# Two h buffers in a gated recurrence: the norms of a token block are issued between the gates of the next

## The chip, the cores and the metric

The kernel runs on the eight cores of one Trainium2 chip. Each core takes one of eight batch elements and works for itself. The metric is the device time in microseconds (us) of the slowest core.

## The reference

A network of two layers on x of 8 x 2048 x 1024 (batch, tokens, features):

```
# layer 0
x = x + attn0(layernorm(x))     # minimal gated recurrence
x = x + ffn0(layernorm(x))      # fake-quantised 4096-wide FFN with LoRA
# layer 1
x = x + attn1(layernorm(x))     # RWKV attention
x = x + tanh(layernorm(x) @ W1 @ A1 @ A2 + bias)

def attn0(x):
    z = sigmoid(x @ Wz + bz); v = x @ Wh + bh
    g = v + 0.5 if v >= 0 else sigmoid(v)
    h[n] = (1 - z[n]) * h[n-1] + z[n] * g[n]      # over the 2048 tokens
    return (h - mean(h)) / sqrt(var(h) + 1e-5) * gamma + beta + x

def fake_quant(w):              # one scale for the whole matrix
    s = max(abs(w)) / 127
    return clip(round(w / s), -128, 127) * s
ffn0: gelu(x @ (fake_quant(W_fc) + LoRA).T + b) @ (fake_quant(W_proj) + LoRA).T + b
```

The recurrence is written with logarithms and a cumulative log-sum-exp in the source; the kernel computes the same h with a scan. The scale of a quantised matrix is known only when all of its 4096 x 1024 elements have been read.

## The kernel before

Features lie on the 128 partitions in eight chunks (KT = 8), tokens along the row; the 2048 tokens of a core are four blocks t of N = 512. Block t of x lies in X[t] (float32, 16 KB a partition) and its normalised bf16 copy in XB[t]. All instructions of an engine run in the order of the program; what one engine waits for from another is a semaphore, named in the code by a token (`need` waits, `done` gives one). Banks of PSUM go round by eight, one 128 x 512 result each.

**Recurrence of layer 0.** For block t, `gates(t, m)` does output chunk m: TensorE multiplies XB[t] by a column strip of Wz and one of Wh (eight matmuls each, L463 and L467), ACT takes two sigmoids (L472, L475), DVE two elementwise steps (L477, L480) and the scan over 512 tokens (L483) into chunk m of one buffer H, with the last column of the block before as start (CAR, copied by L495). After the eight gates come the statistics of h: `stat_one` makes a bf16 copy and a square on ACT (L247, L249), and TensorE sums both over features against a matrix of ones (L258, L259). `rows` turns the sums into a mean row and a row of 1/sqrt(var + eps) (ACT L267, L268, DVE L271, ACT L274, L276). Then follows, for block t+1, the first layernorm: statistics, rows and `ln1_norm` on POOL (L443, L447, and L451, which adds the normalised copy to x), and for block t `layer0`: h minus mean (L500), times the row (L502), scale and shift on ACT (L510), addition to x (L513), statistics of the sum x1, rows, the normalised copy of x1 for the FFN (L522, L524), and a bias on x (L527).

**Work in between.** In blocks 0 and 1 two `comp_step` calls follow each gate: 32 groups of eight matmuls (L408, evicted by L412) that multiply out the three matrices of the last product of the network. A list `fill_list` holds the FFN weights' work in order: 16 reductions for the largest absolute value over chunks of 1 MB of W_fc (`p1_chunk`: a load on SP's queue into one of two buffers, then DVE L295), the scale (`scale_of`: DVE, POOL L305 over partitions, TensorE L308 to spread it, DVE), 8 quantised chunks of 512 KB of W_fc (`quant_chunk`: load, DVE L338, TensorE L343, DVE L346 twice, with two buffers STG), and the same for W_proj. `fill(3)` runs before the first layernorm, and 3 or 4 entries at two places of each `layer0`; what is left runs behind block 3.

**FFN and the rest.** fc(q, t) (L575, gelu on ACT L579) and pr(q, t) (L591, added to X[t] by DVE L595) go over quarters q of the 4096 features and blocks t; the next quarter's weights are quantised between them (`quant_step`). The rest is layer 1.

## Time and profile before

| what | value |
|---|---|
| median of three runs | 1746.6 us (1744.38 to 1754.24) |
| the profiled execution, its time | 1742.8 us |
| its span (the slowest core, 3; cores 1729.6 to 1741.7) | 1741.7 us |
| mean granted clock of TensorE by core | 0.795 to 0.824 |
| busy share of the span: PE, DVE, ACT, POOL | 64%, 53%, 32%, 11% |
| first gate of block 0 / 1 / 2 / 3 | 88.3 / 221.1 / 364.2 / 498.0 us |
| first matmul of pr(0,0) | 699.4 us |

The shares of busy time are averages over very different stages, so the stretches between the marks in the last two lines are read one by one, with the granted clock of each: 1 is the full 2.4 GHz, 0.5 is 1.2 GHz. A line of the trace gives the start, the duration, the engine, the code line and operation, the output and input, and in brackets how long the engine was idle before it and what ended that.

### The profile page before, as it was taken

The page shows a single profiled execution, that of the slowest core. Times are in us where ns is not written, and L with a number is a line of the kernel's source. Part 1 is how long each engine was busy: PE and PEld are TensorE (multiplying, and loading weights), DVE is VectorE, ACT ScalarE, POOL GpSimd, SP SyncE. Part 2 cuts the span into 40 slices and gives each one's busy share as a digit, 9 for nine tenths or more (in the row PEclk, how much of TensorE's full clock was granted, in tenths as well). Part 3 has the DMA queues.
Part 4 walks back from the last instruction along what each step waited for, and adds up shares of the span by engine and source line. Part 5 has one row for each costly group of instructions (what it writes and reads, how often), then busy time and mean ns, then how long its engine had stood idle before and what let it go on. Part 6 is the DMA issues. An engine that isn't in the chain of part 4 may idle for free.

```text
span 1741.7 us, 14727 instructions; the slowest of 8 cores (1729.6 to 1741.7 us)
## 1 busy us (share of the span) xinstructions
PE 1107.9 (64%) x4548; PEld 441.9 (25%) x4548; DVE 928.9 (53%) x1262; ACT 558.7 (32%) x890; POOL 198.2 (11%) x112
## 2 busy tenths in 40 slices
...
GB/s 224 207 29 0 73 73 84 157 73 1 24 97 48 97 217 133 109 49 37 97 61 61 98 67 90 49 49 1 0 1 1 49 1 0 49 1 0 49 1 48
DMA packets 25755, 109.01 MB, mean 63 GB/s; under 512 B 2000, under 2 KB 2128, under 8 KB 23376
## 3 DMA queue, kind: packets, MB, share of 16 engines
...
q14 instruction: 36, 0.29, 0.0%
...
## 4 chain that ended last, share of the span: by engine, by line
PE 42%; DVE 23%; issue 12%; ACT 11%; DMA 9%; POOL 3%; DVEq 0%; SPq 0%; ACTq 0%; POOLq 0%
PE PS L575 13%; PE PS L591 12%; DMA STA<-WFC 3%; DVE XB L643 3%; PE PS L408 3%; ACT SQC L247 3%; PE PS L761 3%; DMA STB<-WFC 2%; ACT SQQ L249 2%; PE PS L797 2%; DVE MX L295 2%; DVE ALF L726 2%; PE PS L258 2%; DMA STB<-WPR 2%; PE PS L463 2%
## 5 line engine op out<-in xcount | busy, mean ns | idle before, releaser
L258 PE MATMUL PS<-SQC,ONES 128*128 128x512 bf16 x160 | 83.6, 523 | 238.5 <-ACT SQQ L249 222.1
L575 PE MATMUL PS<-XB,FCW 128*128 128x512 bf16 x1024 | 226.3, 382 | 1.9 <-DVE PRW L346 1.9
L591 PE MATMUL PS<-HM,PRW 128*128 128x512 bf16 x1024 | 223.9, 379 | 1.1 <-DVE PRW L346 1.1
L579 ACT ACTIVATE HM<-PS,SM,QS 128x512 bf16<-128x512 f32 x128 | 99.8, 780 | 356.6 <-PE PS L575 356.6
L595 DVE SCALAR_TENSOR_TENSOR X<-PS,QS,X 128x512 f32<-128x512 f32 x128 | 93.2, 748 | 159.4 <-PE PS L591 159.3
L575 PEld LDWEIGHTS PS<-XB,FCW 128*128 128x128 bf16 x1024 | 99.9, 98 | 126.7 <-issue 9.7
L591 PEld LDWEIGHTS PS<-HM,PRW 128*128 128x128 bf16 x1024 | 99.5, 98 | 123.8 <-issue 5.4
L463 PE MATMUL PS<-XB,WZB 128*128 128x512 bf16 x256 | 71.9, 432 | 91.7 <-POOL XB L447 68.3
L687 PE MATMUL PS<-XB,WKB 128*128 128x512 bf16 x256 | 67.8, 413 | 95.7 <-DVE XB L643 95.7
L247 ACT ACTIVATE SQC<-X 128x512 bf16<-128x512 f32 x128 | 79.5, 623 | 139.7 <-DVE X L765 66.3
L761 PE MATMUL PS<-XB,WOB 128*128 128x512 bf16 x256 | 64.4, 418 | 74.6 <-POOL XB L751 74.6
L271 DVE TENSOR_TENSOR RS<-PS,RS 128x512 f32<-128x512 f32 x20 | 13.8, 691 | 182.3 <-ACT RS L268 182.3
L703 ACT ACTIVATE EK<-PS,CAR 128x512 f32<-128x512 f32 x32 | 22.0, 689 | 269.7 <-DVE CAR L701 185.7
L258 PEld LDWEIGHTS PS<-SQC,ONES 128*128 128x128 bf16 x160 | 16.3, 102 | 352.9 <-issue 352.4
L751 POOL TENSOR_TENSOR XB<-NUM,DEN 128x512 bf16<-128x512 f32 x32 | 45.8, 1456 | 525.9 <-ACT DEN L749 432.0
L259 PE MATMUL PS<-SQQ,ONES 128*128 128x512 bf16 x160 | 89.0, 556 | 0.0
L295 DVE TENSOR_REDUCE MX<-STB 128x1 f32<-128x2048 f32 x26 | 58.9, 2282 | 31.3 <-DMA STB<-WPR 19.2
L797 PE MATMUL PS<-XB,WCB 128*128 128x512 bf16 x256 | 61.7, 404 | 18.8 <-DVE XB L785 13.5
L477 DVE SCALAR_TENSOR_TENSOR SG<-PS,DR,SG 128x512 f32<-128x512 f32 x32 | 23.6, 739 | 91.6 <-ACT SG L475 91.6
L346 DVE SCALAR_TENSOR_TENSOR FCW<-STG,PS 128x512 bf16<-128x512 f32 x64 | 41.1, 684 | 55.7 <-PE PS L343 51.5
L338 DVE TENSOR_SCALAR STG<-STG,QS 128x1024 f32<-128x1024 f32 x64 | 48.0, 750 | 42.7 <-DMA STG<-WPR 28.6
L249 ACT ACTIVATE SQQ<-X 128x512 bf16<-128x512 f32 x112 | 68.8, 614 | 0.0
(108 smaller groups left out, 1686.5 us busy)
## 6 DMA issues: line engine op xcount, KB each, us to landing
...
WZB<-WZ POOLq DMA_DIRECT2D x1, 2048.0 KB, 30.6
```

The costliest lines, as they stand in the source:

```text
L247: c = S.done(se.activation(SQC[i][:], src, AF.Copy))
L249: q = S.done(se.activation(SQQ[i][:], src, AF.Square))
L258: te.matmul(pb.ap(st.bs), ONES[:], SQC[i][:], start=(kk == 0), stop=(kk == KT - 1))
L259: sq_free[i] = Tq.done(te.matmul(pb.ap(st.bq), ONES[:], SQQ[i][:], start=(kk == 0), stop=(kk == KT - 1)))
L295: r = V.done(ve.tensor_reduce(MX[:, col + c:col + c + 1], s[:], AX.X, OP.max, apply_absolute_value=True))
L463: ins = te.matmul(pb.ap(bz), WZb[:, kk, ms], XB[t][:, kk, :], start=(kk == 0), stop=(kk == KT - 1))
L575: ins = te.matmul(pb.ap(b), FCW[q % 2][:, kk, m * P:(m + 1) * P], XB[t][:, kk, :], start=(kk == 0), stop=(kk == KT - 1))
L579: e = S.done(se.activation(HM[i][:, m, :], pb.ap(b), AF.Gelu, bias=SM[:, 88 + 8 * q + m:89 + 8 * q + m], scale=QS[:, 0:1]))
L591: ins = te.matmul(pb.ap(b), PRW[q % 2][:, kk, m * P:(m + 1) * P], HM[i][:, kk, :], start=(kk == 0), stop=(kk == KT - 1))
L595: x2_tok[t][m] = V.done(ve.scalar_tensor_tensor(X[t][:, m, :], pb.ap(b), QS[:, 4:5], X[t][:, m, :], OP.mult, OP.add))
L761: ins = te.matmul(pb.ap(b), WOb[:, kk, m * P:(m + 1) * P], XB[3][:, kk, :], start=(kk == 0), stop=(kk == KT - 1))
L797: ins = te.matmul(pb.ap(b), WCb[:, kk, m * P:(m + 1) * P], XB[3][:, kk, :], start=(kk == 0), stop=(kk == KT - 1))
```

## The change

- **Two buffers of h.** H becomes H[0] and H[1], used by even and odd blocks; H[1] lies where A2 lay, A2 lies in the place of X[2] until the composition has used it.
- **One program of steps.** `step(t, m)` takes the place of the two loops. `gate_front` (TensorE, ACT) of the next gate is issued ahead of `gate_back` (DVE) of this one. Between them lie pieces of the norms of the block before: row of h and `h_sub` at m = 0, `h_scale` at 1, `h_add` at 2, statistics of x1 at 2 to 4, its row and `x1_sub` at 5, `x1_scale` at 6. Tables say at which step the statistics of the next x, its POOL norm, the composition groups, reductions, quantised chunks and fc groups are issued.
- **Norm rows in PSUM.** The mean and 1/sqrt rows of h and x1 stay in banks 4 to 7; four banks go round for the rest. ACT's scale and shift of h become DVE instructions.
- **Start.** The first norm is done by DVE, not by POOL; Wz and Wh are loaded in halves, and A1, A2, W1 are asked for behind POOL's additions of block 0.
- **Reductions.** 64 chunks of 512 KB in four buffers STX, in the place of XB[2] and XB[3]; two are given up at the norm of block 2, the other two at that of block 3, and two others (TMP, MR) come in block 3. Their loads start when Wh has landed.
- **X2 and X3** are loaded when composition groups 15 and 31 are done; **scale_of** is cut into a front (to TensorE's spreading) and an end that the first quantised chunk issues.
- **FFN.** The 64 matmuls of fc(0,0) stand in step (3,7), those of fc(0,1) in the steps of the last norm; no quantising for q = 1 before pr(0,0).

DVE at the end of block 0, before: the reductions, the copy of the carry and the norm of h stand together behind the rows of two statistics (MX the maxima, STA the chunk buffers, MU and RS rows, H the h of the block, X_43 block 0 of x).

```order
L271 TENSOR_TENSOR RS_103<-PS,RS_103 128x512
L271 TENSOR_TENSOR RS_104<-PS,RS_104 128x512
L295 TENSOR_REDUCE MX<-STA_59 128x1
L295 TENSOR_REDUCE MX<-STA_58 128x1
L295 TENSOR_REDUCE MX<-STA_59 128x1
L495 COPY CAR<-H 128x8
L500 TENSOR_TENSOR H<-H,MU_102 128x2048
L502 TENSOR_TENSOR H<-H,RS_104 128x2048
L500 TENSOR_TENSOR H<-H,MU_102 128x2048
L502 TENSOR_TENSOR H<-H,RS_104 128x2048
L513 TENSOR_TENSOR X_43<-X_43,H 128x2048 x2
L271 TENSOR_TENSOR RS_104<-PS,RS_104 128x512
```

After, from the copy of the carry on (H_69 is the h of block 0, H_70 that of block 1, CG and SG the gates, PS a PSUM bank, STX the chunk buffers, SQT a square row):

```order
L752 COPY CAR<-H_69 128x8
L540 SCALAR_TENSOR_TENSOR SG_89<-PS,DR,SG_89 128x512
L543 SCALAR_TENSOR_TENSOR SG_89<-CG_87,SG_89 128x512
L546 SCALAR_TENSOR_TENSOR H_70<-CG_87,CAR,SG_89 128x512
L310 TENSOR_TENSOR PS<-PS,SQT 128x512
L581 TENSOR_TENSOR H_69<-H_69,PS 128x2048 x2
L347 TENSOR_REDUCE MX<-STX_58 128x1
L347 TENSOR_REDUCE MX<-STX_59 128x1
L347 TENSOR_REDUCE MX<-STX_60 128x1
L540 SCALAR_TENSOR_TENSOR SG_90<-PS,DR,SG_90 128x512
L543 SCALAR_TENSOR_TENSOR SG_90<-CG_88,SG_90 128x512
L546 SCALAR_TENSOR_TENSOR H_70<-CG_88,CAR,SG_90 128x512
```

The subtraction and scaling of block 0's h now stand between the first gates of block 1, and reductions between those.

POOL around the norm of block 2, before: subtraction, product and addition to x go in turn, for each two chunks.

```order
L443 TENSOR_TENSOR TMP<-X_45,MU_101 128x1024
L447 TENSOR_TENSOR XB_49<-TMP,RS_103 128x1024
L451 TENSOR_TENSOR X_45<-X_45,XB_49 128x1024
L443 TENSOR_TENSOR TMP<-X_45,MU_101 128x1024
L447 TENSOR_TENSOR XB_49<-TMP,RS_103 128x1024
L451 TENSOR_TENSOR X_45<-X_45,XB_49 128x1024
L443 TENSOR_TENSOR TMP<-X_45,MU_101 128x1024
L447 TENSOR_TENSOR XB_49<-TMP,RS_103 128x1024
L451 TENSOR_TENSOR X_45<-X_45,XB_49 128x1024
L443 TENSOR_TENSOR TMP<-X_45,MU_101 128x1024
L447 TENSOR_TENSOR XB_49<-TMP,RS_103 128x1024
L451 TENSOR_TENSOR X_45<-X_45,XB_49 128x1024
```

After: the four pairs come first, then the four additions, and behind them the reduction L369 of the scale of W_fc. (X_45, XB_49: block 2.)

```order
L503 TENSOR_TENSOR X_44<-X_44,XB_48 128x1024 x4
L492 TENSOR_TENSOR TMP<-X_45,MU_102 128x1024
L496 TENSOR_TENSOR XB_49<-TMP,RS_104 128x1024
L492 TENSOR_TENSOR TMP<-X_45,MU_102 128x1024
L496 TENSOR_TENSOR XB_49<-TMP,RS_104 128x1024
L492 TENSOR_TENSOR TMP<-X_45,MU_102 128x1024
L496 TENSOR_TENSOR XB_49<-TMP,RS_104 128x1024
L492 TENSOR_TENSOR TMP<-X_45,MU_102 128x1024
L496 TENSOR_TENSOR XB_49<-TMP,RS_104 128x1024
L503 TENSOR_TENSOR X_45<-X_45,XB_49 128x1024 x4
L369 TENSOR_REDUCE MX<-MX 1x1
L58 DMA LOR<-LORI 128x2x2048
```

The additions left the pairs, and the scale's reduction over partitions stands behind all of them.

TensorE around the first gate of block 2, after (L272 and L273 are the statistics, L463 a composition group, here the first four groups of W1, L372 the spreading of the scale, XB_49 block 2):

```order
L272 MATMUL PS<-SQC_106,ONES 128x512
L273 MATMUL PS<-SQQ_109,ONES 128x512
L272 MATMUL PS<-SQC_107,ONES 128x512
L273 MATMUL PS<-SQQ_110,ONES 128x512
L463 MATMUL PS<-PPB,W1B 128x512 x32
L372 MATMUL PS<-MX,ONE_114 128x1
L518 MATMUL PS<-XB_49,WZB 128x512 x8
L523 MATMUL PS<-XB_49,WHB 128x512 x8
L272 MATMUL PS<-SQC_108,ONES 128x512
```

The scale's matmul, which stood behind all gates before, now stands ahead of the first gate of block 2.

TensorE at the end of the recurrence, before (L308 spreads the second scale, L343 the LoRA term of quantised chunks, XB_47 and XB_48 blocks 0 and 1):

```order
L258 MATMUL PS<-SQC_106,ONES 128x512
L259 MATMUL PS<-SQQ_108,ONES 128x512
L308 MATMUL PS<-MX,ONE_110 128x1
L343 MATMUL PS<-LOR 128x512 x16
L575 MATMUL PS<-XB_47,FCW_62 128x512 x64
L343 MATMUL PS<-LOR 128x512 x6
L575 MATMUL PS<-XB_48,FCW_62 128x512 x64
L343 MATMUL PS<-LOR 128x512 x6
L591 MATMUL PS<-HM_70,PRW_64 128x512 x64
```

After (L518 and L523 are the last gate of block 3, L679 the fc groups):

```order
L518 MATMUL PS<-XB_50,WZB 128x512 x8
L523 MATMUL PS<-XB_50,WHB 128x512 x8
L272 MATMUL PS<-SQC_107,ONES 128x512
L273 MATMUL PS<-SQQ_110,ONES 128x512
L679 MATMUL PS<-XB_47,FCW_62 128x512 x64
L272 MATMUL PS<-SQC_108,ONES 128x512
L273 MATMUL PS<-SQQ_111,ONES 128x512
L372 MATMUL PS<-MX,ONE_114 128x1
L679 MATMUL PS<-XB_48,FCW_62 128x512 x16
L272 MATMUL PS<-SQC_106,ONES 128x512
L273 MATMUL PS<-SQQ_109,ONES 128x512
L679 MATMUL PS<-XB_48,FCW_62 128x512 x32
```

All of fc(0,0) now stands behind the last gate's matmuls, ahead of the statistics of the last chunk of h, and fc(0,1) between the statistics of x1.

The diff, cut to its core:

```diff
...
-    A2b = at("A2B", oWB + 16 * KB, [P, KT, D], BF16)
+    A2b = at("A2B", oX + 32 * KB, [P, KT, D], BF16)
...
-    STB = [at("STB%d" % i, oWB + (16 + 8 * i) * KB, [P, 2 * D], F32) for i in range(2)]
+    STX = [at("STX%d" % i, oXB + (16 + 4 * i) * KB, [P, D], F32) for i in range(4)]
...
-    H = at("H", oHB, [P, KT, N], F32)
+    H = [at("H%d" % i, o, [P, KT, N], F32) for i, o in ((0, oHB), (1, oWB + 16 * KB))]
...
-    wz_tok = cast_load("wz", WZb[:], WZ)
-    wh_tok = cast_load("wh", WHb[:], WH)
...
+    wz_tok = []
+    wh_tok = []
+    for h in range(2):
+        hs = slice(h * N, (h + 1) * N)
+        wz_tok.append(cast_load("wz%d" % h, WZb[:, :, hs], WZ[:, :, hs]))
+        wh_tok.append(cast_load("wh%d" % h, WHb[:, :, hs], WH[:, :, hs]))
+    x_in[1, 0] = load("x10", X[1][:, 0:4, :], XT[:, 1, 0:4, :], wz_tok[0])
...
+        st.var = V.done(ve.tensor_sub(pb.ap(st.bq), pb.ap(st.bq), SQT[:]))
+        sqt_free[0] = st.var
...
+        c = S.done(se.activation(pb.ap(st.bq), pb.ap(st.bq), AF.Ln, bias=SM[:, 120:121]))
+        S.need(c)
+        return S.done(se.activation(pb.ap(st.bq), pb.ap(st.bq), AF.Exp, scale=-0.5))
...
+    def p1_load():
+        while p1_bufs and p1_next[0] < len(chunks):
+            name, ap_, tok = p1_bufs.pop(0)
+            w, q, k8 = chunks[p1_next[0]]
+            d = load(name, ap_, (WFC, WPR)[w][q, k8], tok)
+            p1_wait.append((p1_next[0], name, ap_, d))
+            p1_next[0] += 1
+
+    def p1_add(name, ap_, *toks):
+        Y.need(*toks)
+        p1_bufs.append((name, ap_, None))
+        p1_load()
+
+    def p1_reduce():
+        if not p1_wait:
+            return
+        c, name, ap_, d = p1_wait.pop(0)
+        V.need(d, const_tok)
+        col = c % 32
+        r = V.done(ve.tensor_reduce(MX[:, col:col + 1], ap_, AX.X, OP.max, apply_absolute_value=True))
+        p1_last[name] = r
+        if name not in p1_off:
+            p1_bufs.append((name, ap_, r))
+            p1_load()
+        if c == 31:
+            fin_fc()
+        if c == 63:
+            fin_pr()
...
+    def p1_retire(*names):
+
+        p1_off.update(names)
+        while any(w[1] in p1_off for w in p1_wait):
+            p1_reduce()
+        p1_bufs[:] = [b for b in p1_bufs if b[0] not in p1_off]
...
+        return b, t_, qcol
+
+    def scale_end(b, t_, qcol):
         V.need(t_)
...
         if i == 15:
             cp["a_free"] = t_
-            p1["wb"] = t_
+            x_in[2, 0] = load("x20", X[2][:, 0:4, :], XT[:, 2, 0:4, :], t_)
+            x_in[2, 1] = load("x21", X[2][:, 4:8, :], XT[:, 2, 4:8, :])
         if i == 31:
+            x_in[3, 0] = load("x30", X[3][:, 0:4, :], XT[:, 3, 0:4, :], t_)
+            x_in[3, 1] = load("x31", X[3][:, 4:8, :], XT[:, 3, 4:8, :])
...
-            G.need(b)
+        row_free[0] = (b,)
+        for j in range(4):
+            js = slice(2 * j, 2 * j + 2)
+            G.need(xn_tok[t, j])
             y_tok[t, j] = G.done(ge.tensor_add(X[t][:, js, :], X[t][:, js, :], XB[t][:, js, :]))
-        row_free[0] = (b,)
...
+    def gate_front(t, m):
         ms = slice(m * P, (m + 1) * P)
+        Tq.need(wz_tok[m // 4])
         bz = pb.take(Tq)
         for kk in range(KT):
+            Tq.need(xn_tok[t, kk // 2])
...
+    def gate_back(t, m):
+
+        bh, th, c, s = front[t, m]
...
-        cv_free[i] = V.done(ve.tensor_tensor_scan(H[:, m, :], CG[i][:], SG[i][:], init, OP.mult, OP.subtract))
...
-    def layer0(t, sth, sc):
...
-    FILL1 = (3, 3, 4, 4)
-    FILL2 = (3, 3, 4, 4)
-
-    fill(3)
-    rt = ln1_stats(0)
-    ln1_norm(0, rt)
...
+    def h_sub(t):
+        h = H[t % 2]
+        st = sth[t]
+        V.need(st.tok, car_tok[0])
+        for hs in HALF:
+            st.sub = V.done(ve.tensor_sub(h[:, hs, :], h[:, hs, :], bc(pb.ap(st.bs), 4)))
+
+    def h_scale(t, rt):
+        h = H[t % 2]
+        st = sth[t]
+        V.need(st.sub, rt)
         for m in range(KT):
-            sc[m] = gates(t, m)
-            if t < 2:
-                comp_step()
-                comp_step()
+            st.mul = V.done(ve.scalar_tensor_tensor(h[:, m, :], h[:, m, :], SM[:, 16 + m:17 + m],
+                                                    pb.ap(st.bq), OP.mult, OP.mult))
...
+    def h_add(t):
+        h = H[t % 2]
+        V.need(sth[t].mul)
...
+            V.need(y_tok[t, m // 2])
+            x1_tok[t, m] = V.done(ve.scalar_tensor_tensor(X[t][:, m, :], h[:, m, :], SM[:, 24 + m:25 + m],
+                                                          X[t][:, m, :], OP.add, OP.add))
+
+    def x1_sub(t):
+        h = H[t % 2]
+        st = st2[t]
+        V.need(st.tok, x1_tok[t, KT - 1])
+        for hs in HALF:
+            st.sub = V.done(ve.tensor_sub(h[:, hs, :], X[t][:, hs, :], bc(pb.ap(st.bs), 4)))
...
+    def x1_scale(t, rt):
+        h = H[t % 2]
+        st = st2[t]
+        V.need(st.sub, rt)
+        for hs in HALF:
+            xh_tok[t] = V.done(ve.tensor_mul(XB[t][:, hs, :], h[:, hs, :], bc(pb.ap(st.bq), 4)))
...
+    def add_b(t):
+
+        S.need(sub2_tok[t])
+        for m in range(KT):
+            e = S.done(se.activation(X[t][:, m, :], X[t][:, m, :], AF.Identity, bias=SM[:, 32 + m:33 + m]))
...
+    rows_pa(st)
+    V.need(st.tok, x_in[0, 0], x_in[0, 1])
+    for hs in HALF:
+        a = V.done(ve.tensor_sub(H[0][:, hs, :], X[0][:, hs, :], bc(pb.ap(st.bs), 4)))
+    rt = rows_pb(st)
+    V.need(a, rt)
+    for j, hs in enumerate(HALF):
+        b = V.done(ve.tensor_mul(XB[0][:, hs, :], H[0][:, hs, :], bc(pb.ap(st.bq), 4)))
+        xn_tok[0, 2 * j] = xn_tok[0, 2 * j + 1] = b
...
+    a1_tok = cast_load("a1", A1b[:], A1T)
+    a2_tok = cast_load("a2", A2b[:], A2I)
+    w1_tok = cast_load("w1", W1b[:], W1T)
+    Y.need(wh_tok[1])
+    p1_load()
...
+    COMP = {1: (0, 0, 6, 10, 0, 0, 4, 4), 2: (4, 4, 0, 0, 0, 0, 0, 0)}
+    FILL = {0: (0, 0, 1, 1, 1, 1, 2, 2), 1: (3, 2, 3, 6, 6, 0, 2, 2),
...
+    def step(t, m):
+        u = t - 1
+        if t < NT:
+            if m + 1 < KT:
+                gate_front(t, m + 1)
+            elif t + 1 < NT:
+                gate_front(t + 1, 0)
+            gate_back(t, m)
+        for _ in range(FCG.get(t, NONE)[m]):
+            fc_group(*fcg.pop(0))
+
+        if u >= 0:
+            if m == 0:
+                h_stats(u, (7,))
+                rows_pa(sth[u])
+                h_sub(u)
+                rt1["h"] = rows_pb(sth[u])
+            if m == 1:
+                h_scale(u, rt1["h"])
+            if m == 2:
+                h_add(u)
+                x1_stats(u, range(0, 2))
+            if m == 3:
+                x1_stats(u, range(2, 5))
+            if m == 4:
+                x1_stats(u, range(5, 8))
+            if m == 5:
+                rows_pa(st2[u])
+                x1_sub(u)
+                rt1["x"] = rows_pb(st2[u])
+            if m == 6:
+                x1_scale(u, rt1["x"])
+        if t in LN1_AT and m in LN1_AT[t]:
+            ln1_stats(*LN1_AT[t][m])
...
+            if t == 1:
+                p1_retire("stx0", "stx1")
...
+            ln1_norm(t + 1, r)
+        if t < NT and m in HS_AT[t]:
+            h_stats(t, HS_AT[t][m])
+        for _ in range(COMP.get(t, NONE)[m]):
+            comp_step()
+        for _ in range(FILL.get(t, NONE)[m]):
+            p1_reduce()
...
+    gate_front(0, 0)
+    for t in range(NT):
+        for m in range(KT):
+            step(t, m)
+    assert p1_next[0] == 64 and not p1_wait, (p1_next, len(p1_wait))
+    for m in range(KT):
+        step(NT, m)
...
-            fc(q, t)
+            if q > 0 or t >= 2:
...
+            if q == 0 and t == 1:
+                pr(0, 0)
+                quant_step(2)
...
```

## Rows read from the trace of the kernel before

**Rows 1.** Stretches: bounds, length, busy PE PEld DVE ACT POOL (count), PEclk, DMA, GB/s.

```profile
0.00:88.30 88.30, 7.45 (x16) 1.24 (x17) 8.45 (x10) 13.61 (x22) 33.20 (x24) 0.63 1.00 215
88.30:221.10 132.80, 79.94 (x304) 28.63 (x305) 53.96 (x36) 57.07 (x93) 42.87 (x17) 0.72 0.13 32
221.10:364.20 143.10, 77.45 (x306) 29.24 (x305) 71.48 (x44) 64.37 (x106) 41.52 (x17) 0.76 0.29 96
364.20:498.00 133.80, 60.10 (x193) 18.70 (x192) 62.06 (x57) 58.52 (x95) 31.50 (x17) 0.67 0.09 32
498.00:699.38 201.38, 91.20 (x321) 32.22 (x320) 124.42 (x112) 65.84 (x100) 0.31 (x1) 0.65 0.38 128
699.38:1741.70 1042.32, 791.80 (x3413) 331.84 (x3412) 608.53 (x1005) 299.27 (x474) 48.85 (x36) 0.87 0.14 40
```

**Rows 2.** Chain of waits, first 100 us: start, us, what ran.

```profile
3.46 34.55 DMA STA<-WFC
...
40.55 16.95 DMA STA<-WFC
...
59.80 0.69 DVE RS L271
...
62.21 2.35 POOL TMP L443
...
88.30 3.31 PE PS L463 x8
...
93.33 3.45 PE PS L408 x16
```

**Rows 3.** Timeline of DVE in the start (one chunk stands between these).

```profile
38.18 2.29 DVE L295 TENSOR_REDUCE MX<-STA 128x1 f32<-128x2048 f32 x1 [30.70 <-DMA STA<-WFC]
...
57.59 2.29 DVE L295 TENSOR_REDUCE MX<-STA 128x1 f32<-128x2048 f32 x1 [7.09 <-DMA STA<-WFC]
```

**Rows 4.** Timeline of DVE, one gate of block 2.

```profile
397.12 0.73 DVE L477 SCALAR_TENSOR_TENSOR SG<-PS,DR,SG 128x512 f32<-128x512 f32 x1
397.96 0.69 DVE L480 SCALAR_TENSOR_TENSOR SG<-CG,SG 128x512 f32<-128x512 f32 x1
398.76 1.28 DVE L483 TENSOR_TENSOR_SCAN H<-CG,CAR,SG 128x512 f32<-128x512 f32 x1
```

**Rows 5.** Timelines of DVE and POOL in the norms of blocks 1 and 2.

```profile
323.01 2.29 DVE L295 TENSOR_REDUCE MX<-STB 128x1 f32<-128x2048 f32 x1 [3.37 <-DMA STB<-WFC]
324.76 2.12 POOL L451 TENSOR_TENSOR X<-X,XB 128x1024 f32<-128x1024 f32 x1
327.01 4.31 DVE L500 TENSOR_TENSOR H<-H,MU 128x2048 f32<-128x2048 f32 x1
329.32 4.20 POOL L447 TENSOR_TENSOR XB<-TMP,RS 128x1024 bf16<-128x1024 f32 x1
...
466.38 2.29 DVE L500 TENSOR_TENSOR H<-H,MU 128x2048 f32<-128x2048 f32 x1
```

**Rows 6.** Timeline of DVE, quantised chunks of W_proj in two buffers.

```profile
653.76 0.68 DVE L346 SCALAR_TENSOR_TENSOR PRW<-STG,PS 128x512 bf16<-128x512 f32 x1
...
658.38 0.75 DVE L338 TENSOR_SCALAR STG<-STG,QS 128x1024 f32<-128x1024 f32 x1 [1.82 <-DMA STG<-WPR]
```

**Rows 7.** Timeline at the start of pr(0,0), TensorE and DVE.

```profile
699.38 13.99 PE L591 MATMUL PS<-HM,PRW 128*128 128x512 bf16 x64
705.71 3.38 DVE L595 SCALAR_TENSOR_TENSOR X<-PS,QS,X 128x512 f32<-128x512 f32 x5
```

**Rows 8.** Timeline of TensorE at the scale of W_fc.

```profile
459.18 0.55 PE L308 MATMUL PS<-MX,ONE 1*128 1x1 f32 x2 [32.83 <-POOL MX L305]
```

**Rows 9.** DMA issues: transfer, queue, count, KB each, us from issue to landing.

```profile
WHB<-WH POOLq DMA_DIRECT2D x1, 2048.0 KB, 48.7
...
WCD<-WCE SPq DMA_DIRECT2D x1, 2048.0 KB, 8.6
```

**Rows 10.** Timeline of ACT, statistics of h in block 0.

```profile
145.73 0.62 ACT L247 ACTIVATE SQC<-H 128x512 bf16<-128x512 f32 x1
```

More of the change, by code:

```diff
@@ new lines, in build @@
+    p1_bufs = [("stx%d" % i, STX[i][:], None) for i in range(4)]
+    p1_wait = []
+    p1_next = [0]
+    p1_last = {}
+    p1_off = set()
+    chunks = [(w, q, k8) for w in range(2) for q in range(4) for k8 in range(8)]
+    def p1_load():
[5 more added lines that the diff above has]
+            p1_next[0] += 1
@@ L559, in build, with ln1_stats, h_stats @@
-    while fill_list:
-        fill(1)
+    sub2_tok = {}
+    st1 = {}
+    sth = {}
+    st2 = {}
+    x1_tok = {}
+    HALF = (slice(0, 4), slice(4, 8))
+    def ln1_stats(t, kks):
+        if t not in st1:
+            st1[t] = Stats(ctx=0, pair=(t + 1) % 2)
+        for kk in kks:
+            stat_one(st1[t], kk, X[t][:, kk, :], x_in[t, kk // 4])
+    def h_stats(t, kks):
+        if t not in sth:
+            sth[t] = Stats(pair=t % 2)
+        for kk in kks:
+            stat_one(sth[t], kk, H[t % 2][:, kk, :], sc[t, kk])
```

324 lines of the change are left out of this document (162 added, 162 removed).

## The prediction

> **What bounds the kernel now.** I read the table of stretches first, cut at the starts of the four token blocks and of the second FFN product, pr(0,0) [rows 1]. The part that the diff rewrites ends at 699.4 us; in it no engine is busy more than two thirds of a stretch, and the granted clock is 0.63 to 0.76, against 0.87 in the 1042 us behind it, which the change hardly touches. So up to 699.4 the engines wait for each other in turn. The chain of waits says how [rows 2]: gate work cannot start before 88.3, because the first layernorm's variance row (DVE L271) stands behind three abs-max reductions on DVE that wait for 1 MB weight chunks (34.55 and 16.95 us in the chain), and then comes a normalisation on POOL in pieces of 2.3 us. Those chunks arrive every 9.7 us while the weights are also being loaded [rows 3]. Behind the start each block runs its eight gates, then, with TensorE idle, the two norms of h: that is where 132.8, 143.1 and 133.8 us of a block go, of which DVE has 54 to 71 us of work.
>
> **Prices.** A gate costs DVE 0.73 + 0.69 + 1.28, and 2.83 with its gaps [rows 4]; TensorE pays 2 x 1.73 = 3.45 at full clock and twice 3.31 at half [rows 2]. A 2048-wide subtraction or product takes 2.29 [rows 5], so a 1024-wide reduction half of that, 1.2 with its gap (estimate from L295 [rows 3]). A 512-wide instruction that reads PSUM takes 0.68 [rows 7]. One quantised chunk is 0.75 + 2 x 0.68 = 2.1 on DVE [rows 6].
>
> DVE's work up to pr(0,0) is then 32 gates x 2.83 = 91; per block h_sub 4.6, h_scale and h_add (8 x 0.66 each) 10.6, x1_sub and x1_scale 9.2, four times 24.4 = 98, and the first norm 9.2; 64 reductions 77; 16 quantised chunks 34: 309 us. It was 54 to 124 per stretch before, so the work hardly changes; only the order does.
>
> **Start.** The reductions leave the front of DVE and the first norm moves from POOL to DVE. Stats of x end near 20 (the loads of x are first on the queue, and L271 at 59.8 stood only behind the reductions), then 4 x 2.29 and the rows give a first gate at 30. Against 88.3 that is 58 us less. Wz and Wh now come in halves; both whole landed in 48.7 [rows 9], so the first halves of the two, half the bytes, are there for a first gate near 30 (estimate).
>
> **Block 0, 30 to 85.** DVE has 32 us of work, TensorE 28. But the chunk loads now stand behind the last half of Wh, which lands at 43 to 51 (WHB took 48.7 [rows 9]); the eight reductions then get 0.5 MB each 4.85 us, half the old pace [rows 3], while A1, A2 and W1 are cast: 50 + 8 x 4.85 = 89, less the overlap of the first load, 85. This is the chunks' worst pace; the same loads at the other end, 2 to 4 us, would give 70.
>
> **Block 1, 85 to 217.** Steps 0 and 1 are DVE's: gate, h_sub, variance, three reductions 11.7; gate, h_scale, two reductions 10.5; 108. Steps 2 and 3 are TensorE's: two gate fronts and 16 composition groups of 1.73 are 34.6, with stats 40; 148. Here a new wait comes: A2 lies in the place of token block 2, so the load of X2 waits for the last of those groups and brings 8.6 us (price of another 2 MB load [rows 9]); eight reductions' chunks queue behind it on SP (9.6); its statistics are 16 activations of 0.62 [rows 10], the row 3, and x1_sub lies ahead of it on DVE (4.6): norm 2 can start on POOL at 185. POOL then has four pairs of 2.3 and four additions of 2.1 [rows 5], 28 us, and 3 for collisions: 216. The scale of fc (POOL L369) is queued behind all of them, the additions too, and TensorE's L372 waits for it in front of the first gate of block 2; the row of before shows this very wait with 32.83 us of idle TensorE [rows 8]. So 217.
>
> **Block 2, 217 to 337.** TensorE's last 16 groups and gates to 255 (16 x 1.73 + 3 x 3.45); then SP has X3 and the store of WC (8 to 9 us each [rows 9]) ahead of nine reductions that run in two buffers only. What two buffers cost is read from the quantising loop: from a buffer's last use, 654.44, to its next, 658.38, 3.9 us, 4.2 on average [rows 6]; with 1.2 for the reduction a pair every 5.4: 293. Steps 5 to 7 have 32 us of DVE and a collision with POOL's norm 3, 12: 337.
>
> **Block 3, 337 to 421.** Steps 0 to 2, DVE 31 and 5 of waits: 373. In steps 3 to 7 sixteen reductions in pairs: 8 x 5.4 = 43, and 5: 421.
>
> **Tail, to 481.** The last norm: DVE 26; eight quantised chunks 17; two rows of 3 and one set of statistics that nothing covers, 10: 16. fc(0,0) and fc(0,1) (14 us each as the pr product [rows 7]) lie under this on TensorE, which is why moving them costs nothing; without that cover they would be 28. Six chunks that were quantised before pr(0,0) now come behind it, 13 us of DVE beside 28 us of TensorE per block: no cost.
>
> **The sum.** pr(0,0) starts at 481 in place of 699.4, 218 less; the rest stays. The profiled execution took 1742.8 (span 1741.7), so 1524.6; the median of the runs is 3.8 above it: 1528.
>
> **One rule weighed.** The four 2048-wide instructions of a block that now read the row from PSUM have one input in SBUF. Before, with two, L500 took 4.31 beside POOL and 2.29 alone, and POOL's product 4.20; the one-input reduction L295 took 2.29 beside POOL [rows 5]. I take 0 for the collision, by that row; at L500's price the four that meet POOL cost 8 more. The Trainium skill, SBUF — State Buffer, section "Who interferes with whom", says that a DVE instruction with at most one SBUF input does not contend with GpSimd and one with two does, as these rows show. It also speaks against the change: L543, the scan and h_add keep two SBUF inputs and now run beside POOL's norm, where before gates and norms stood apart.
>
> **Rivals.**
> (a) As walked, 1528: 0.60.
> (b) All loads and POOL's norms hide, and DVE's sum decides: 30 + 309 + 46 for the tail's 16 and waits at the two norms = 385, 1432. For it: four buffers, DMA share of 0.09 to 0.29 in the blocks [rows 1]. Against it: two buffers at a time, and X2 that cannot come earlier: 0.12.
> (c) TensorE stays at the lower level, 1.2 GHz, and the fronts and backs, one gate apart in order, do not cover it. 16 gates of blocks 2 and 3 x 3.45 more = 55, half to all of it on the path: 1555 to 1583. For it: the clock was 0.65 to 0.76 wherever TensorE was broken up by waits [rows 1], and block 3 has no composition groups to fill TensorE: 0.20. The Trainium skill, TensorE: Matmul & The Clock Gate, section "HAM oscillation — how this bites in real kernels", says that bursts of matmuls between waits fall back to the lower level each time, so it would make (c) likelier than (a); these rows agree on the level, but the walk is bound by DVE and loads in most places.
> (d) The norm steps still run alone, because each block's first gate waits for the previous block's h through the carry or a buffer: only the start is saved, 1746.6 − 58 = 1688. Against it: in the order the h steps of block t−1 stand between gates of t on DVE: 0.05.
> (e) Slower: every one of the 64 reductions shows its load on DVE. Without reductions the path needs 30 + 232 + 29 of waits = 291, so it loses from (699.4 − 291)/64 = 6.4 us a chunk on. At the 16.95 of a 1 MB load in the chain [rows 2], 8.5 a chunk: 291 + 544 = 835, 1882. The 4.85 loaded and about 2.7 in pairs speak against it: 0.03.
>
> **Numbers.** The likeliest is (a). From (b) only its slower half is in the range, from (c) all: 1465 to 1595. The lower end is the walk with chunk loads at 70 in block 0 (−15), no wait for L369 (−31) and tail waits of 0 (−16); the upper end (c) with the collisions at 8. A measurement of this kernel can tell about 0.5% from no change; faster by more 0.96, within 0.01, slower 0.03.
>
> **What would show it.** First gate near 30; a gap of TensorE ahead of L372 with POOL L503 busy before it; DVE idle ahead of the reductions with DMA STX as releaser in block 0, block 2's steps 3 and 4 and the end of block 3, of 2 to 5 us; pr(0,0) near 481; a rest of 1042 us from there. Gate fronts of 6.9 in blocks 2 and 3 with DVE waiting for ACT would be (c). The number is wrong if the rest grows, for example by places that are swapped for PRW and WC, or if ACT, which gains some 11 table loads, becomes what the gates wait for.

## The result and the profile after

The changed kernel takes 1610.7 us (median) against 1745.5 for the kernel before in the same comparison; the ratio is 0.9216, 95% interval 0.9177 to 0.9254. It is 135 us faster where 218 were forecast, and outside the range of 1465 to 1595. pr(0,0) starts at 559.3 on the profiled core, not at 481. Some executions are disturbed and several per cent longer; the ratios and the times of runs given below leave them out.

The page's span line, and the stretches of core 5, cut at the first gate matmul, at DVE's first step of blocks 1, 2 and 3 (of block 2: TensorE's first gate matmul), at the end of block 3's last step and at pr(0,0); columns as in [rows 1]:

```profile
span 1608.4 us, 14710 instructions; the slowest of 8 cores (1597.1 to 1608.4 us)
0.00:37.64 37.64, 5.88 (x16) 1.64 (x17) 8.17 (x11) 11.38 (x20) 8.02 (x12) 0.95 0.99 189
37.64:104.63 66.99, 50.50 (x182) 18.22 (x183) 45.27 (x36) 32.75 (x54) 43.29 (x19) 0.86 0.96 193
104.63:245.61 140.98, 77.66 (x309) 29.68 (x308) 85.25 (x79) 54.35 (x90) 28.91 (x13) 0.79 0.34 112
245.61:378.12 132.51, 87.25 (x310) 30.21 (x310) 81.77 (x82) 62.38 (x101) 31.18 (x13) 0.82 0.36 109
378.12:473.59 95.47, 58.09 (x180) 19.01 (x179) 70.82 (x77) 38.34 (x59) 0.00 (x0) 0.75 0.35 113
473.59:559.28 85.69, 42.46 (x131) 13.24 (x130) 41.61 (x53) 39.28 (x59) 0.31 (x1) 0.70 0.14 41
559.28:1608.40 1049.12, 798.21 (x3424) 333.54 (x3424) 617.37 (x1016) 309.39 (x490) 48.49 (x36) 0.86 0.15 42
```

DVE is busier per stretch than in [rows 1], but still no engine is busy for much more than three quarters of one. Against the walk, mark by mark:

| mark | forecast | measured | missed in this part |
|---|---|---|---|
| first gate matmul | 30 | 37.6 | 7.6 |
| block 1's first step on DVE | 85 | 104.6 | 12.0 |
| block 2's first gate matmul | 217 | 245.6 | 9.0 |
| block 3's first step on DVE | 337 | 378.1 | 12.5 |
| end of block 3's last step | 421 | 473.6 | 11.5 |
| pr(0,0) | 481 | 559.3 | 25.7 |
| rest of the program | 1042.3 | 1049.1 | 6.8 |

The miss has no single place. What DVE and TensorE waited for between the first gate and the end of block 3, the main lines (us in total, times, longest):

```profile
DVE MX L347 <- DMA STX<-WFC: 39.8, 4, 37.0
DVE PS L310 <- ACT SQT L308: 26.5, 4, 15.0
DVE MX L347 <- DMA STX<-WPR: 20.0, 4, 11.9
```
```profile
PE PS L272 <- ACT SQQ L260: 87.1, 57, 17.0
PE PS L272 <- DVE X L597: 17.5, 1, 17.5
PE PS L372 <- POOL MX L369: 16.4, 1, 16.4
```

Loads cost DVE some 73 us (the 60 shown and 13.6 in block 3's buffers TMP and MR), the walk's kind of wait; but TensorE's largest wait, 87 us in 57 pieces, is for ACT's squares in front of the sums of the statistics, and the walk has a term of that kind only in block 1 (5 us) and in the tail. It shows best in the chain of waits in block 3 (core 5; start, us, what):

```profile
424.26 1.73 PE PS L518 x8
425.99 1.74 PE PS L523 x8
...
427.81 0.69 ACT SG L531
428.50 0.52 ACT SQC L258
...
433.17 0.53 ACT SQQ L260
...
433.84 0.38 PE PS L272
434.21 0.22 PE PS L273
434.43 1.73 PE PS L518 x8
```

From one gate's matmuls to the next's are 10.2 us, and in this ring there is neither DVE nor a load: 3.5 of matmuls, a sigmoid, five copies and five squares of h and x1 on ACT, their sums on TensorE, and only behind them, in TensorE's order, the next gate. The chain of block 0 runs through the same ring from the first gate to block 1, with DVE in it for one row (L285, 0.7 us).

### The profile page after: what moved, and what is told of

Its sections match the earlier page's. It is cut to its first block, busy times and chain, and to the rows that moved or that the text cites. A ratio compares the mean times of both kernels' runs of the same rounds, so it can differ in the third digit from the quotient of the medians.

```text
span 1608.4 us, 14710 instructions; the slowest of 8 cores (1597.1 to 1608.4 us)
## 1 busy us (share of the span) xinstructions
PE 1120.0 (70%) x4548; PEld 445.5 (28%) x4548; DVE 950.3 (59%) x1346; ACT 547.9 (34%) x873; POOL 160.2 (10%) x94
## 3 DMA queue, kind: packets, MB, share of 16 engines
q0 software_dynamic: 8128, 19.92, 7.6%
## 4 chain that ended last, share of the span: by engine, by line
PE 46%; DVE 22%; issue 13%; ACT 12%; DMA 5%; POOL 1%; DVEq 0%; ACTq 0%; SPq 0%; POOLq 0%
PE PS L679 13%; PE PS L779 13%; PE PS L953 4%; ACT SQC L258 3%; ACT SQQ L260 3%; PE PS L523 3%; DVE XB L831 3%; PE PS L518 2%; DVE ALF L918 2%; PE PS L989 2%; PE PS L463 2%; DMA STX<-WPR 2%; PE PS L272 2%; PE PS L410 2%; DMA STX<-WFC 1%
## 5 line engine op out<-in xcount | busy, mean ns | idle before, releaser
L679 PE MATMUL PS<-XB,FCW 128*128 128x512 bf16 x1024 | 231.3, 387 | 13.4 <-DVE SG L540 11.5
L272 PE MATMUL PS<-SQC,ONES 128*128 128x512 bf16 x160 | 77.9, 487 | 208.1 <-ACT SQQ L260 159.0
L679 PEld LDWEIGHTS PS<-XB,FCW 128*128 128x128 bf16 x1024 | 100.9, 99 | 142.0 <-issue 28.1
L779 PEld LDWEIGHTS PS<-HM,PRW 128*128 128x128 bf16 x1024 | 99.8, 98 | 132.6 <-issue 15.1
L272 PEld LDWEIGHTS PS<-SQC,ONES 128*128 128x128 bf16 x160 | 16.1, 101 | 306.6 <-issue 306.1
L943 POOL TENSOR_TENSOR XB<-NUM,DEN 128x512 bf16<-128x512 f32 x32 | 45.5, 1441 | 525.2 <-ACT DEN L941 430.2
L347 DVE TENSOR_REDUCE MX<-STX 128x1 f32<-128x1024 f32 x48 | 56.4, 1206 | 60.1 <-DMA STX<-WFC 39.8
L518 PE MATMUL PS<-XB,WZB 128*128 128x512 bf16 x256 | 79.3, 465 | 9.0 <-DVE XB L637 8.8
L273 PE MATMUL PS<-SQQ,ONES 128*128 128x512 bf16 x160 | 82.0, 512 | 0.0
L523 PE MATMUL PS<-XB,WHB 128*128 128x512 bf16 x256 | 69.0, 418 | 11.7 <-DVE FCW L413 6.2
L260 ACT ACTIVATE SQQ<-X 128x512 bf16<-128x512 f32 x124 | 76.3, 615 | 0.0
L405 DVE TENSOR_SCALAR STG<-STG,QS 128x1024 f32<-128x1024 f32 x64 | 51.5, 804 | 38.4 <-DMA STG<-WPR 25.6
L831 DVE SCALAR_TENSOR_TENSOR XB<-DX,SM,XN 128x512 bf16<-128x512 f32 x96 | 66.4, 746 | 1.3
```

Of the source, the lines that this page charges most:

```text
L260: q = S.done(se.activation(SQQ[i][:], src, AF.Square))
L272: te.matmul(pb.ap(st.bs), ONES[:], SQC[i][:], start=(kk == 0), stop=(kk == KT - 1))
L518: ins = te.matmul(pb.ap(bz), WZb[:, kk, ms], XB[t][:, kk, :], start=(kk == 0), stop=(kk == KT - 1))
L523: ins = te.matmul(pb.ap(bh), WHb[:, kk, ms], XB[t][:, kk, :], start=(kk == 0), stop=(kk == KT - 1))
L679: ins = te.matmul(pb.ap(b), FCW[q % 2][:, kk, m * P:(m + 1) * P], XB[t][:, kk, :], start=(kk == 0), stop=(kk == KT - 1))
L779: ins = te.matmul(pb.ap(b), PRW[q % 2][:, kk, m * P:(m + 1) * P], HM[i][:, kk, :], start=(kk == 0), stop=(kk == KT - 1))
```

## Experiments on single waits

**tail: the norm of block 3 ahead of the fc groups.**

```diff
-    FCG = {3: (0, 0, 0, 0, 0, 0, 0, 8), 4: (2, 2, 2, 1, 1, 0, 0, 0)}
+    FCG = {3: (0, 0, 0, 0, 0, 0, 0, 3), 4: (5, 2, 2, 2, 2, 0, 0, 0)}
...
+        if t == NT:
+            fcs()          # the step's fc groups, now behind its norm work
...
+    add_b(0)
+    add_b(1)               # at the end of the last norm
```

> Only the order at the end of the recurrence is changed: three of fc(0,0)'s eight groups stay ahead, the last chunk's statistics and rows of h come before the other five, the fc groups of the last norm come behind each step's norm work, and the two bias additions on ACT (L623, 8 x 0.6 us each) come at the very end. In the changed kernel DVE waits 23.5 us for the row of h of block 3 (L310 at 497.25, behind SQT on ACT). Theory A (the fc groups, their gelus and the bias additions, moved ahead in order, hold up the last norm): that wait falls below 6, pr(0,0) starts about 20 to 25 us earlier, total about 1588. Rival B (the tail is set by the loads and quantising of W_proj, and by DVE's own work): the wait only moves, under 6 us gained, 1605 or more.

Timeline of DVE on core 5, the changed kernel, and then tail:

```profile
497.25 0.70 DVE L310 TENSOR_TENSOR PS<-PS,SQT 128x512 f32<-128x512 f32 x1 [23.50 <-ACT SQT L308]
```
```profile
480.50 0.70 DVE L310 TENSOR_TENSOR PS<-PS,SQT 128x512 f32<-128x512 f32 x1 [2.94 <-ACT SQT L308]
...
513.24 1.28 DVE L413 SCALAR_TENSOR_TENSOR PRW<-STG,PS 128x512 bf16<-128x512 f32 x2 [15.11 <-PE PS L410]
```

The wait for the row went from 23.5 to 2.9, as A says, but a new one of 15.1 came: the LoRA matmul of the first quantised chunk stands behind the fc groups on TensorE. By the medians of the eight cores pr(0,0) came 17 us earlier (538.3, from 555.6), while the rest behind it grew from 1049.6 to 1053.8; the cause is open. The total is 1601.0, ratio 0.9182 (0.9158 to 0.9207): 9 us gained by the times, 6 by the ratios, whose intervals overlap. Between A and B.

**nofc: the fc products behind the norm again.**

```diff
-    FCG = {3: (0, 0, 0, 0, 0, 0, 0, 8), 4: (2, 2, 2, 1, 1, 0, 0, 0)}
+    FCG = {}
...
-            if q > 0 or t >= 2:
-                fc(q, t)
+            fc(q, t)
```

> Undoes one part of the change: fc(0,0) and fc(0,1) stand behind the last norm again, as before. Theory A (moving them was not free: it put 25 us into the norm): the tail from the last scan to the end of the norm falls from 86 to about 60 us, and 28 us of fc come behind it, so the total stays within 8 us of the changed kernel, 1605 to 1620. Rival B (the move hides 28 us as forecast): 1635 to 1642.

1605.7 us, ratio 0.9211 (0.9193 to 0.9229): undoing this part loses nothing. Timelines of core 5, last step of block 3 and end of the norm on DVE, fc and pr on TensorE:

```profile
454.09 0.74 DVE L540 SCALAR_TENSOR_TENSOR SG<-PS,DR,SG 128x512 f32<-128x512 f32 x1
...
463.93 0.70 DVE L310 TENSOR_TENSOR PS<-PS,SQT 128x512 f32<-128x512 f32 x1 [2.94 <-ACT SQT L308]
...
502.82 4.48 DVE L613 TENSOR_TENSOR XB<-H,PS 128x2048 bf16<-128x2048 f32 x2
```
```profile
508.97 30.18 PE L679 MATMUL PS<-XB,FCW 128*128 128x512 bf16 x128 [5.34 <-DVE PRW L413]
538.99 6.21 PE L779 MATMUL PS<-HM,PRW 128*128 128x512 bf16 x28
```

The norm alone takes 53 us from the last gate step, within the forecast's 60; the products then stand open for 30. Put under the norm, they stretch it: from the last L540 to pr(0,0) are 84.9 us here and 91.6 in the changed kernel. So A: the 28 us that the forecast hid for nothing were paid back within the norm.

**comp: the first sixteen composition groups earlier.**

```diff
-    COMP = {1: (0, 0, 6, 10, 0, 0, 4, 4), 2: (4, 4, 0, 0, 0, 0, 0, 0)}
+    COMP = {0: (0, 0, 0, 0, 0, 1, 1, 2), 1: (6, 6, 0, 0, 0, 0, 4, 4), 2: (4, 4, 0, 0, 0, 0, 0, 0)}
```

> The first sixteen composition groups are moved from steps 2 and 3 of block 1 to the end of block 0 and steps 0 and 1 of block 1, nothing else. In the changed kernel SP waits until 173.8 for group 15 before it loads X2, the reductions' loads queue behind that, and DVE stands 37.0 us (148.4 to 185.5). Theory A (that queue is what sets block 1): group 15 ends near 140, the idle time falls under 12, the first gate of block 2 comes 20 to 28 us earlier than 245.6, total 1585 to 1592. Rival B (the reductions' loads or TensorE take its place): under 8 us gained, 1603 or more.

In the changed kernel DVE's one great gap is this (timeline of DVE, core 5):

```profile
185.46 1.22 DVE L347 TENSOR_REDUCE MX<-STX 128x1 f32<-128x1024 f32 x1 [37.04 <-DMA STX<-WFC]
```

In comp the longest wait for a chunk of W_fc is 3.6 us on core 0 and 11.0 on core 4. DVE's first step of block 2 comes at 226.7 (median of the eight cores; 249.5 in the changed kernel), pr(0,0) at 533 (555.6). The total, slowest core, is 0.9165 of before (0.9064 to 0.9265), by ratio not to be told from no gain: of two runs, the one of 1590.8, with cores granted 0.846 to 0.856, keeps 20 of the 22 us, and that of 1604.8, the profiled one, keeps 6; its cores 4 and 5 were granted 0.833 and 0.837 (see under hardware). A holds for the mechanism; for the total one run lies in A's range and one in B's.

**scale: L372 issued with the first quantised chunk.**

```diff
     def scale_of(qcol):
-        Tq.need(g, const_tok)
-        t_ = Tq.done(te.matmul(..., ONE1[:], MX[0:1, 33:34], ...))
+        return g, qcol      # scale_end issues the matmul
```

> TensorE's matmul that spreads the scale (L372) is issued with the first quantised chunk, three steps later, and no longer ahead of the first gate of block 2. There TensorE waits 16.4 us for POOL, whose product for the gate ends at 236.3 and whose additions end at 244.6. Theory A: the first gate of block 2 starts near 237, 8 us earlier, and all of it stays to the end: about 1603. Rival B: the next waits of block 2 (DVE for the row of h, for loads) take it back: within 3 us of 1611.

Timeline of TensorE at the first gate of block 2:

```profile
234.36 1.01 PE L518 MATMUL PS<-XB,WZB 128*128 128x512 bf16 x2 [4.97 <-POOL XB L496]
```

The wait of 16.4 for the scale is gone, 4.97 for POOL's last product is left, and DVE's first step of block 2 comes at 235 to 242 on the eight cores (244 to 253). By the medians that is 11 us, and 10 of them are still there at pr(0,0) (545.4), as A says; but the rest is 3 us longer (1053.0), and the runs are 1605.3 to 1607.1 against 1609.5 to 1611.1: four us stay in the total, by ratio (0.9213, 0.9179 to 0.9247) not to be told from none.

**whole: Wz and Wh loaded whole.** The two loops of halves are replaced by one cast each.

> Undoes one part: Wz and Wh are each loaded and cast as a whole again, not in halves. In the changed kernel POOL stands 16.4 us in the issue of the fourth half (from 4.4 to 20.8), its squares of x start at 21.7, and the first gate's matmuls at 37.6, where 30 was forecast. Theory A (the issue of the halves holds up POOL): the squares start before 13, and the first gate waits for the whole of Wz, 31 to 34, and its second half for Wh, 45 to 50; so the first gate step comes at 48 to 52 in place of 45, and the total is 0 to 6 longer. Rival B (something else holds POOL, the stats start no earlier): total 5 to 12 longer.

Timeline of POOL in the changed kernel, then POOL and TensorE in whole:

```profile
20.80 0.88 POOL L58 DMA_DIRECT2D WHB<-WH  x1 [16.43 <-issue]
21.70 2.04 POOL L263 TENSOR_TENSOR SQQ<-X 128x512 bf16<-128x512 f32 x2
```
```profile
6.51 2.04 POOL L259 TENSOR_TENSOR SQQ<-X 128x512 bf16<-128x512 f32 x2 [3.27 <-DMA X<-XT]
...
27.59 1.87 PE L514 MATMUL PS<-XB,WZB 128*128 128x512 bf16 x4 [8.48 <-DVE XB L633]
...
43.60 3.57 PE L519 MATMUL PS<-XB,WHB 128*128 128x512 bf16 x8 [11.95 <-DMA WHB<-WH]
```

Without the halves the squares start at 6.5 and the first gate matmul at 27.6, so the forecast's 30 was right for everything but the issue of the casts. But then the gate waits for the whole of Wh, and the first step on DVE comes at 47 to 49 on the eight cores instead of 42.6 to 45.5. 1617.5 us, ratio 0.9264 (0.9213 to 0.9315): the halves are worth keeping, or do no harm. A for the mechanism; the total, 7 us longer, is just above A's range and fits B's too.

## Experiments on what sets the steps

**psum: gate steps write to PSUM.**

```diff
-        g = V.done(ve.scalar_tensor_tensor(SG[i][:], pb.ap(bh), DR[...], SG[i][:], OP.add, OP.max))
-        pb.give(bh, g)
+        g = V.done(ve.scalar_tensor_tensor(pb.ap(bh), pb.ap(bh), DR[...], SG[i][:], OP.add, OP.max))
...
-        u = V.done(ve.scalar_tensor_tensor(SG[i][:], CG[i][:], 1.0, SG[i][:], ...))
+        u = V.done(ve.scalar_tensor_tensor(pb.ap(bh), CG[i][:], 1.0, pb.ap(bh), ...))
```

> The two elementwise steps of a gate (L540, L543) write into the gate's PSUM bank in place of SG, so that L543 and the scan L546 read one operand from SBUF and not two; the bank is given back after the scan. In the changed kernel beside POOL's norms L543 takes up to 2.83 us in place of 0.69 and the scan 3.18 in place of 1.28; the excess over all 32 gates is 24 us, 14 of it in block 0. Theory A (these collisions were the term that the sum priced too low): no gate step is stretched, block 1's first gate step comes at about 92 in place of 104, and the total falls by 12 to 22, 1589 to 1599. Rival B (loads and POOL's norm set the pace there and the stretch lies beside them): the steps get shorter, DVE waits more, the total within 5 of 1611.

Ratio 0.9267 (0.9209 to 0.9325), runs of 1608.8 to 1620.2, median 1616.6: no gain. Block 0 on DVE, the changed kernel's worst pair, and such steps in all4 (below, core 3), which has this edit:

```profile
70.91 2.83 DVE L543 SCALAR_TENSOR_TENSOR SG<-CG,SG 128x512 f32<-128x512 f32 x1
73.85 3.18 DVE L546 TENSOR_TENSOR_SCAN H<-CG,SG 128x512 f32<-128x512 f32 x1
```
```profile
79.91 0.76 DVE L540 SCALAR_TENSOR_TENSOR PS<-PS,DR,SG 128x512 f32<-128x512 f32 x1 [2.97 <-ACT SG L531]
80.78 0.70 DVE L542 SCALAR_TENSOR_TENSOR PS<-CG,PS 128x512 f32<-128x512 f32 x1
81.58 1.22 DVE L545 TENSOR_TENSOR_SCAN H<-CG,PS 128x512 f32<-128x512 f32 x1
```

The stretch is gone and DVE waits 3 us for ACT's sigmoid in its place: B (the median total just misses its 5), and the question became what ACT waits for.

**nored: no reductions and no loads for them.** `p1_load` loads nothing and `p1_reduce` takes no maximum.

> Leaves out the 64 reductions and their 64 loads; the two scales come from a constant. It measures what the reductions cost altogether. In the changed kernel DVE works 77 us on them and waits 74 for their loads up to 559. Theory A (as in the sum: work and waits lie on the path): pr(0,0) starts 110 to 150 us earlier, total 1460 to 1500. Rival B (the chain of norms of each block, with TensorE's and ACT's parts, is what sets the pace, and reductions fill its gaps): 40 to 80 us earlier, 1530 to 1570.

1572.7 us, ratio 0.9004 (0.8958 to 0.9050): 38 us, B, and a little less than B's lower figure. pr(0,0) starts at 519 (median), still 38 behind the walk, with the 64 loads and 77 us of DVE's work taken out; rival (e) of the prediction had put the path without reductions at 291. TensorE's wait for squares stays (core 7, first gate to 430 us):

```profile
PE PS L272 <- ACT SQQ L260: 71.5, 57, 6.1
```

So the path is not the sum of the longest engines, which is how the walk priced it. By medians the 37 us at pr(0,0) are 2 in block 0, 12 in block 1, 9 in block 2 and 17 in block 3, and the tail is 4 longer: the reductions lie in gaps at the start and on the path in block 3.

**all4: tail, comp, scale and psum together.**

> The edits of tail, comp, scale and psum together. Alone, on most cores, tail brought pr(0,0) 11 to 20 us earlier, comp 22 to 28, scale 5 to 15. If they take away different waits (A) they add up: pr(0,0) at 485 to 500, total 1535 to 1555. If each only moves the wait to the next one (B), the sum is little more than the largest, total 1575 to 1590.

Runs of 1556.5 to 1560.8, ratio 0.8923 (0.8866 to 0.8979), pr(0,0) at 487 to 500 on the eight cores. A, though the total is 2 us above its bound by the median: the waits are different ones and add. By the medians at pr(0,0), 17 (tail), 23 (comp) and 10 (scale) make 50, and together they give 62; where the other 12 come from is open.

**lag: the sums of the statistics one gate later.**

```diff
-        te.matmul(pb.ap(st.bs), ONES[:], SQC[i][:], ...)
-        sq_free[i] = Tq.done(te.matmul(pb.ap(st.bq), ONES[:], SQQ[i][:], ...))
+        late.append((st, kk, i, c, q))   # flush() issues the two matmuls
...
         zh_tok[0] = th                   # gate_front, behind its 16 matmuls
+        flush()
```

`flush` also stands in front of each row, and the oldest sum is issued when the three square buffers are full.

> The matmuls of the statistics (L272, L273) are issued on TensorE one step later, behind the next gate's 16 matmuls, and no longer straight behind ACT's squares; only the order on TensorE changes (and what has to wait for three square buffers). Theory A (a ring between TensorE and ACT sets the steps: gate matmuls 3.5, sigmoid 0.7, copy and square of one to three chunks 1.0 each on ACT, their sums on TensorE 0.4, and only then the next gate's matmuls, 7 to 10 us a step, which neither DVE nor loads enter): steps of blocks 0 and 3 get 2 to 3 us shorter, the composition groups of block 1 no longer wait for x1, total 1570 to 1590. Rival B (DVE and the loads of the reductions are next at once): total within 8 of 1611.

Runs of 1566.3 to 1572.3, ratio 0.8975 (0.8898 to 0.9052): 42 us by the ratios, the largest single gain, from the order of one engine: A, a little better than its range. Starts of the gates' matmuls (3,4) to (3,7) in the changed kernel, and (3,5) to (3,7) in lag, on TensorE:

```profile
411.98 3.59 PE L518 MATMUL PS<-XB,WZB 128*128 128x512 bf16 x8
...
424.10 1.89 PE L518 MATMUL PS<-XB,WZB 128*128 128x512 bf16 x8
...
434.27 1.89 PE L518 MATMUL PS<-XB,WZB 128*128 128x512 bf16 x8
...
444.81 2.81 PE L518 MATMUL PS<-XB,WZB 128*128 128x512 bf16 x8
```
```profile
395.77 1.89 PE L530 MATMUL PS<-XB,WZB 128*128 128x512 bf16 x8
...
402.82 1.89 PE L530 MATMUL PS<-XB,WZB 128*128 128x512 bf16 x8
...
407.57 1.89 PE L530 MATMUL PS<-XB,WZB 128*128 128x512 bf16 x8
```

10 to 12 us from gate to gate became 5 to 7, and the chain at the end of block 3 now runs over the loads, as the walk had it (lag, chain of waits):

```profile
418.29 3.61 DMA MR<-WPR
...
432.76 4.92 DMA MR<-WPR
```

By the medians of the eight cores, pr(0,0) came from 555.6 to 508.3: 2.6 of it in block 0, 13 in block 1, 7 in block 2, 8 in block 3, and 17 in the tail, where the sums had stood between the fc groups as well. In block 0, where A had steps 2 to 3 us shorter, DVE took over: from 60.6 to 100.1 us (core 5) it is idle for 0.4, with its gate steps still stretched beside POOL.

**lag4, all5 and lag4nored: the edits together.** lag4 has tail, comp, scale and lag; all5 also psum; lag4nored is lag4 without reductions and their loads.

> The edits of tail, comp, scale and lag together, gate steps in SG as in the changed kernel. With theory A of lag the gains of four different waits add: 1525 to 1545. With rival B it stays at 1555 to 1565, as the version with tail, comp, scale and psum.

> As lag4, and the gate steps in PSUM as well. Alone the gate steps in PSUM took all the stretch beside POOL away (scan 1.22 to 1.28 throughout) and gained nothing; DVE waited for ACT's sigmoid in its place. If the ring between TensorE and ACT hid it (A), then with the ring opened the 24 us of stretch lie on the path in part: 6 to 15 faster than lag4. If it is hidden by the loads as well (B), the same as lag4 within 4.

> As lag4, and leaves out the 64 reductions and their 64 loads; the two scales come from a constant. In the changed kernel leaving them out gained only 38 us of the 77 of DVE work and 74 of waiting, because other chains set the steps. If those chains are what lag4 shortens (A), the reductions are worth more here: 60 to 90 below lag4. If not (B), 40 or less.

lag4 takes 1532.1 us, ratio 0.8760 (0.8667 to 0.8853), A. all5 takes 1528.1, 0.8741 (0.8668 to 0.8813): 4 below lag4, 3 by the ratios and within their intervals, the edge of B; the collisions are still nearly all covered. It is the fastest version that does all of the work, 83 us below the changed kernel; that this is the forecast's own number is chance, since its parts differ: pr(0,0) at 466 (median) against 481. lag4nored has runs of 1472.3 to 1476.1, 0.8429 (0.8337 to 0.8520), 58 below lag4 by the ratios: between A and B, close to A's 60. The reductions cost 37 us behind the ring and 58 without it.

Steps 3 to 7 of block 3, by medians, show that the ring and the reductions with their loads set them in turn: 59.5 us in the changed kernel, 54.8 in lag, 42.0 in nored and 35.5 in lag4nored (which has the other edits too), where the walk had 48.

## Why the prediction was wrong, step by step

- **The walk's method** is the step that failed: each group of steps was priced by its longest engine or by its loads, with a few us of waits. Where the group has little else, the price held: "Steps 0 to 2, DVE 31 and 5 of waits" of block 3 took 36.2 us (core 5), and "steps 5 to 7" of block 2, "32 us of DVE" and 12, took 43.8, though 6.2 of that was a wait for the LoRA matmul and not a collision. It failed where engines wait for each other: block 0 took 67.0 for 55, steps 3 to 7 of block 3 ("8 x 5.4 = 43, and 5") 59.3 for 48, and the tail 85.7 for 60. nored showed that the path is longer than the walk's even with the reductions removed, and lag that a ring of TensorE and ACT, in which the sums of statistics stand ahead of the next gate, was worth 42 us. The prediction's last sign of being wrong, ACT as what the gates wait for, is near to this, but by the copies and squares and not mainly by table loads.
- **Rival (c)** had the coupling in order, but gave it to the clock, and at 27 to 55 us it was too cheap. The gates' matmuls of blocks 2 and 3 took some 21 us more than at 1.73 for eight (core 5, by their starts), not 55, and 9 of that in the first three gates of block 3, where the walk's price held. In the ring shown above they run at 1.73.
- **The tail, 60 us.** "Which is why moving them costs nothing": wrong, the term that missed most, 26 us. The 60 itself was right for a norm without them (53 in nofc, and the last chunks behind it); fc(0,0), its gelus and the bias additions came ahead of the last statistics in TensorE's and ACT's order (23.5 us of DVE's wait).
- **Block 1, the new wait for X2.** Named rightly, and the forecast said what queues behind it on SP. Group 15 ended at 173.8 and not at 148: 19.6 of this is the later start of the block, 6 are steps 0 to 3, where the groups stand behind statistics of x1 that wait 17.5 us for DVE (L597), and 3.6 more came before POOL's norm (40.6 for 37). What was missed is that DVE's next gate is queued behind the reductions that wait, 37.0 us, and that the groups need not stand there at all: comp brought block 2 23 us earlier (medians).
- **L372 behind POOL's additions.** Named rightly: norm and additions took 30.1 us (214.4 to 244.6) for the forecast's 31, and 216 became 245 with all that lay ahead. The wait was there (16.4), worth 11 us at its place and about 4 at the end.
- **Block 2, X3 and nine reductions, 255 to 293.** Right in kind: the loads set it (core 5, chain of waits). But X3, the store of WC and the reductions took 47.6 us (286.7 to 334.3) and not 38, and the first chunk behind X3 and WC came only 24 us after X3 was asked for.

```profile
289.81 20.96 DMA STX<-WPR
```

- **Block 0's loads at 4.85 us a chunk.** Wrong in kind: no reduction of block 0 waits. The ring took that place, with one wait that the walk lacks: DVE stands 13.3 us for the variance row of the next x, behind its 16 copies and squares on ACT (timeline of DVE, core 5). Collisions, 13 us, lie beside. all5, with neither the sums ahead of the gates nor collisions, still comes to block 1 at 98 (median) and not at 85: the row's wait is left (11.3 on core 1), and the composition groups that comp put into block 0 wait for A2, which lands at 86.0 (core 1, chain of waits). That may also be why all5 is so little faster than lag4; it was not tried without comp.

```profile
65.08 0.69 DVE L285 TENSOR_TENSOR RS<-PS,RS 128x512 f32<-128x512 f32 x1 [13.27 <-ACT RS L283]
```
```profile
46.87 39.15 DMA A2B<-A2I
```

- **Collisions, "3" and "12".** Under-priced as work (L543 and the scan: 24 us over their prices in [rows 4]) and yet nearly free as time: psum 0, all5 against lag4 4 us. The rule weighed there held in all rows: the 2048-wide instructions with their row in PSUM (L581, L605, L613) stayed at 2.28 and less.
- **The start at 30.** The squares of x wait for POOL, which stood in the issue of a cast; 7.6 us.
- **"Six chunks ... no cost".** They cost some 6 us in the rest. pr(0,0) itself ran 15.65 (13.99 in [rows 7]) behind a wait for the last chunk, their 12 LoRA matmuls add some 0.2 each on TensorE, and some products waited 0.7 for DVE (timeline of TensorE):

```profile
559.28 15.65 PE L779 MATMUL PS<-HM,PRW 128*128 128x512 bf16 x64 [8.06 <-DVE PRW L413]
...
607.67 13.97 PE L679 MATMUL PS<-XB,FCW 128*128 128x512 bf16 x64 [0.71 <-DVE FCW L413]
```
